# ScalarE's second transposes ahead of its third exponentials, and a norm's power inside the key sum, in a macaron block of two expert layers around causal attention

### What does this kernel compute?

```python
x = x + 0.5 * ffn(layernorm(x), Wr, Wi, Wo)     # 8 experts, the 2 best by softmax(x @ Wr)
x = x + attn(layernorm(x), W_qkv, W_o)          # 16 heads of 64, causal, RoPE on 32 of the 64
x = x + 0.5 * ffn(layernorm(x), Wr, Wi, Wo)

# attn
scores = where(causal, -inf, Q @ K.T) / sqrt(64)
out = softmax(scores) @ V
return out @ W_o
```

### What was edited?

It has two parts. On ScalarE, `copy_pt` of unit 1's first head is issued before the exponentials of unit 2 in all 16 pairs, no longer behind them. For the attention norm of batch 1, GpSimd issues the power (`roots` of place "b") between product and sum of the key rotation, no longer behind the sum, and VectorE applies the norm in a new place "n", ahead of `normalise`, no longer in "e" behind it. Other entries of place "b" hold no S, so `roots` issues an instruction there only in pair 5 of batch 0. No instruction is added or taken away.

```diff
-    (5, 'e'): [('A', 1)],
+    (5, 'n'): [('A', 1)],
 }
@@ ScalarE, body
                             run(extras(p, "post", first, last), b, first)
+                            copy_pt(b, 0, p, 1, (0,))
                             exps(b, p, 2)
-                            copy_pt(b, 0, p, 1, (0,))
                             run(extras(p, "end", first, last), b, first)
@@ VectorE, body
                             run(extras(p, "post", first, last), b)
+                            own(b, p, "n", first, last)
                             if started:
                                 normalise(b, sh, pp, first)
@@ GpSimd, sum_rotated
-                    def sum_rotated(b, sh, p, n):
+                    def sum_rotated(b, sh, p, n, between=lambda: None):
                         pool.tensor_tensor(rot[:, r, n + 1, :], rot[:, r, n + 1, :], tables[:, n + 1, :], ALU.mult
                                            ).then_inc(sin_done, 1)
+
+                        between()
 
                         pool.wait_ge(sin_done, sums(k, n) - 2)
@@ GpSimd, body
-                                sum_rotated(b, nsh, pn, 2)
+                                sum_rotated(b, nsh, pn, 2, lambda: roots(b, p, "b", first, last))
                             for n in LOWER_WEIGHTS.get(p, ()) if first else ():
                                 lower_weights(n)
-                            roots(b, p, "bcd", first, last)
+                            if not (started and more):
+                                roots(b, p, "b", first, last)
+                            roots(b, p, "cd", first, last)
```

### What does the profiler show before the change?

One profiled execution on the slowest core, in us unless ns is written; L12 is line 12 of the kernel. 1 busy time (PEld: TensorE's weight loads), 2 busy tenths in 40 slices (PEclk: granted clock), 3 DMA queues, 4 the chain that ended last, 5 costly groups with the idle time before them and its releaser, 6 DMA issues.

```text
span 257.7 us, 4465 instructions; the slowest of 8 cores (255.6 to 257.7 us)
## 1 busy us (share of the span) xinstructions
PE 235.8 (92%) x1418; PEld 157.9 (61%) x1418; DVE 184.9 (72%) x629; ACT 158.5 (62%) x488; POOL 125.7 (49%) x124
## 2 busy tenths in 40 slices
PE   7699996799999999989999999989999979999980
PEld 6488754467556757645765665555757646666760
DVE  3398589686996777976866469678486984753596
ACT  1248128468766464777668766876665758582733
POOL 2126448594669567837071609073452430404754
PEclk9999999999999999999999999999999999999997
DMA  5991000000000000000000000000000000000011
GB/s 81 304 325 53 0 0 1 0 3 1 0 4 0 0 3 1 1 3 0 3 0 0 1 3 1 0 3 0 0 4 0 0 3 1 0 4 0 0 41 41
DMA packets 4326, 5.69 MB, mean 22 GB/s; under 512 B 592, under 2 KB 2896, under 8 KB 4176
## 3 DMA queue, kind: packets, MB, share of 16 engines
q1 hardware_dynamic: 3744, 5.22, 7.1%
q10 hardware_dynamic: 560, 0.20, 0.3%
HBM read 4.89 MB, written 0.52 MB: 21 GB/s over the span
## 4 chain that ended last, share of the span: by engine, by line
PE 65%; DVE 17%; ACT 5%; POOL 4%; issue 4%; DMA 3%; SPq 0%; DVEq 0%; POOLq 0%; ACTq 0%
PE banks L498 14%; PE banks L532 11%; PE banks L512 11%; PE banks L393 5%; PE banks L565 5%; DVE probs L1097 4%; PE banks L386 3%; DMA probsT<-in_L_ffn_Wo_dram 3%; DVE rot L1057 3%; PE banks L474 3%; PE banks L387 3%; PE banks L388 3%; ACT probs L752 3%; PE banks L478 2%; PE banks L475 2%
## 5 line engine op out<-in xcount | busy, mean ns | idle before, releaser
L752 ACT ACTIVATE probs<-probs,negmax 128x512 f32<-128x512 f32 (+3 forms) x128 | 70.5, 554 | 27.4 <-DVE negmax L1097 27.4
L1097 DVE CUSTOM_DVE_ANT_0 probs<-banks,causal 128x512 f32<-128x512 f32 (+3 forms) x128 | 56.2, 485 | 34.9 <-PE banks L498 34.8
L1263 POOL TENSOR_TENSOR rot<-rot,tables 128x512 f32<-128x512 f32 x30 | 38.8, 1292 | 60.5 <-DVE rot L1057 59.3
L764 ACT ACTIVATE probsT<-banks 128x512 f32<-128x512 f32 (+3 forms) x128 | 47.4, 431 | 29.9 <-PE banks L512 29.8
L512 PEld LDWEIGHTS banks<-ident,probs 128*128 128x128 f32 x320 | 34.9, 141 | 29.4 <-issue 16.2
L498 PE MATMUL banks<-rot 64*128 64x512 f32 (+3 forms) x256 | 47.2, 467 | 4.6 <-ACT probsT L764 4.6
L512 PE MATMUL banks<-ident,probs 128*128 128x128 f32 x320 | 46.3, 280 | 0.0
L1267 POOL TENSOR_TENSOR rot<-rot 128x512 f32<-128x512 f32 x30 | 38.5, 1283 | 2.4
L532 PE MATMUL banks<-probsT,V 128*64 128x128 f32 (+3 forms) x256 | 38.2, 439 | 0.3 <-ACT probsT L764 0.2
L498 PEld LDWEIGHTS banks<-rot 64*128 64x128 f32 x256 | 20.8, 185 | 21.4 <-ACT probsT L764 8.8
L752 ACT ACTIVATION_READ_ACCUMULATOR probs<-probs,negmax 128x1 f32 x128 | 24.2, 189 | 0.0
(11 more groups left out here) (103 smaller groups left out, 338.5 us busy)
## 6 DMA issues: line engine op xcount, KB each, us to landing
wn<-in_L_attn_W_qkv_dram SPq DMA_DIRECT2D x1, 1024.0 KB, 8.5
probsT<-in_L_ffn_Wi_dram SPq DMA_DIRECT2D x2, 256.0 KB, 5.3
probsT<-in_L_ffn_Wo_dram SPq DMA_DIRECT2D x2, 256.0 KB, 6.6
wn<-in_L_attn_W_qkv_dram SPq DMA_DIRECT2D x1, 512.0 KB, 10.9
WoT<-in_L_attn_W_o_dram SPq DMA_DIRECT2D x1, 512.0 KB, 11.3
tables<-in_cos_q_dram SPq DMA_DIRECT2D x1, 256.0 KB, 8.3
tables<-in_sin_q_dram SPq DMA_DIRECT2D x1, 256.0 KB, 8.5
tables<-in_cos_k_dram SPq DMA_DIRECT2D x1, 256.0 KB, 8.7
```

What stands on the lines that cost most here:

```text
L752: ex = act.activation(probs[:, a, cols], probs[:, a, cols], ACT.Exp, scale=-1.0, bias=negmax[:, a, i:i + 1], accum_out=den[:, p % 2, i, a: ...
L764: cp = act.activation(probsT[:, a, 0:i + 1, i * P:(i + 1) * P], of.rearrange("p (j c) -> p j c", c=P), ACT.Copy)
L1097: mx = dve.tensor_tensor_reduce(probs[:, a, cols], unit_bank(pair, u, a)[:, at:at + (i + 1) * P], causal[:, S - (i + 1) * P:S], -1.0, 3e38 ...
L1263: pool.tensor_tensor(rot[:, r, n + 1, :], rot[:, r, n + 1, :], tables[:, n + 1, :], ALU.mult).then_inc(sin_done, 1)
```

### What were the times without the change?

| what | value |
|---|---|
| median of 3 runs | 261.87 us (261.1 to 573.91) |
| the profiled execution, its own time | 259.5 us |
| its span on the slowest core | 257.7 us |
| span of the eight cores | 255.6 to 257.7 us |
| TensorE busy | 235.8 us, 92% |
| VectorE busy | 184.9 us, 72% |
| ScalarE busy | 158.5 us, 62% |
| GpSimd busy | 125.7 us, 49% |
| granted TensorE clock | 0.990 to 0.995 of full speed |

### What was expected?

TensorE bounds the kernel, so its gaps can be won: five gains less a 0.07 us cost give 3.20 us, taking 261.87 to 258.67, stated as 258.6 us (chance 0.52), range 256.8 to 261.4.

### Faster or slower?

Change in run time: -1.3%.

The changed kernel takes 256.61 us (median of 4 runs, 255.78 to 257.89) against 261.56 before (median of 4). The ratio of its runs to those of before is 0.9873, 95% interval 0.9827 to 0.9919: 1.3% less, some 3.3 us. The profiled execution fell from 259.5 to 256.27 us, by 3.2. The two medians of the first measurement lie further apart, by 4.95 us, and the one of before still counts the stray run of 573.91; I go by the ratios and by the profiled executions. The forecast was 258.6 us and a reduction of 3.2. The level that I had taken for the kernel before, 261.87, was high (eleven later runs of it have a median of 259.43), so that the median after stands 0.2 us under the low end of the range, while the difference, by ratio and profile, is as forecast.

What follows compares the result with a forecast made beforehand.

Steps and rivals of the forecast that it cites:

- TensorE keeps the pace: Whole kernel: TensorE is busy 235.8 of 257.7 us, so only its gaps can be won without taking work away.
- The slower rival: `invert` holds VectorE at all 15 seams, since exponentials end 0.60 us later per pair: 267.7 us; chance 0.03.
- the one with VectorE in front: Rival: VectorE, not TensorE, decides when a pair is over; gain 1.43 us, so 260.4; chance 0.24.
- Batch 0, pair 2 to 3: Seam where scores are allowed at 72.63, before TensorE's own work ends; the whole gap goes, gain 0.61 us.
- Batch 1, pair 2 to 3: Seam where scores are allowed at 173.49 instead of 174.43; gain 0.94 us, 0.31 stays as a gap.
- Batch 1, pair 5 to 6: Seam where the copy fits ScalarE's idle time; exponentials of unit 1 and third scores come earlier, gain 1.13 us.
- Batch 1, pair 1: Seam to pair 2: the series before V's copy, which T2 awaits, begins earlier; gain 0.29 of 0.60 us.
- The norm: Batch 0, pair 5: applications start 0.91 us earlier; gain 0.30 if GpSimd's sum holds the first, otherwise 0.91.
- the row of L912: Sister line of the norm's applications, 278 ns as a rule, at most 1295 beside GpSimd; basis for the held case.
- The costs: Later exponentials are covered everywhere except at the end of batch 1, where 0.07 us is lost once.
- The sum: All terms together: 0.61 + 0.94 + 1.13 + 0.29 + 0.30 - 0.07 = 3.20 us gained.

Runs made afterwards that it cites:

- e1: Kernel before with only ScalarE's order changed, the norm as before; execution 257.41 us beside 259.87 for the kernel before.
- e8: Changed kernel with both heads' second copies ahead of the third exponentials; execution 260.13 us beside 261.45 for the kernel before.
- e7: Changed kernel with VectorE's expert product of batch 1, pair 5 behind pair 6's first maxima; pair 6 takes 11.11 us, not 11.22.
- e10: Changed kernel with GpSimd's key rotation waiting for VectorE's gates in two pairs; pair 3 of batch 0 13.87 us, pair 6 of batch 1 10.93.
- e2: Changed kernel with ScalarE's old order, so the norm's change alone; pair 5 of batch 0 takes 11.59 us, nothing else changes.
- e4: Changed kernel with GpSimd's key sum in batch 0, pair 5 waiting until the norm is applied; pair 5 takes 10.94 us.
- e9: Changed kernel with the copy between the two heads' third exponentials; 1.7 to 2.2 us more than the changed kernel over all pairs.
- e11: Changed kernel with three GpSimd waits and ScalarE's old order in two pairs; 254.59 us, ratio 0.9811 to the kernel before.
- e5: Changed kernel with the norm applied ahead of `normalise` but the power behind GpSimd's key sum; pair 5 of batch 0 takes 11.87 us.
- e6: Changed kernel with ScalarE's old order in batch 0, pair 1 and batch 1, pair 7; pair 1 takes 12.02 us against 12.07.
- c1: Changed kernel measured again, unaltered; 256.65 us, ratio 0.9885 to the kernel before.

### Why was the prediction right, and where not?

- **TensorE keeps the pace, and its gaps are what can be won.** Shown: every term arrives in e1, and e8 makes `invert` wait 21.5 us with next to no loss at the seams that have cover. The slower rival and the one with VectorE in front both fall. The argument against the slower one was weaker than it reads, though: its 1.45 us are the mean of 24 waits, not what every pair has. e8 is what shows the room.
- **Batch 0, pair 2 to 3: 0.61 forecast, 0.69 measured.** The gap went as forecast; the other 0.08 us are not explained. But the forecast let VectorE's lateness at this seam cost TensorE nothing, and read only the maxima behind the expert product, not the PSUM bank that it empties. On a core where GpSimd wins the tie this costs 1.28 us. That step was missing.
- **Batch 1, pair 2 to 3: 0.94 forecast, 0.85 measured.** The terms that were off are the time from the first transpose to the copy, 0.70 for 0.63, and from the copy to the scores, 0.80 for 0.77.
- **Batch 1, pair 5 to 6: 1.13 forecast, 1.41 measured** (1.70 won, 0.29 given back in pair 6). No gap stands before the first scores and a new one before the third, of 0.19 where I named 0.5. In the kernel before the first scores begin at 210.42 and the exponentials of unit 1 at 214.37; its third scores:

```profile
217.22 0.70 PE L498 MATMUL banks<-rot 64*128 64x256 f32 x4
```

In the kernel after, first scores, exponentials of unit 1 and third scores:

```profile
206.75 1.13 PE L498 MATMUL banks<-rot 64*128 64x512 f32 x4
...
211.25 0.60 ACT L752 ACTIVATE probs<-probs,negmax 128x384 f32<-128x384 f32 x1
...
213.84 0.70 PE L498 MATMUL banks<-rot 64*128 64x256 f32 x4 [0.19 <-ACT probsT L764]
```

  The exponentials came out right: 211.25 - 206.75 = 4.50 us behind the first scores, forecast 213.24 - 208.80 = 4.44. The step that was off is the last one, that the third scores move by as much. Before, they followed the first scores by 217.22 - 210.42 = 6.80 with no idle time of TensorE noted ahead of them, so the chain through ScalarE had some slack; now they follow by 7.09, so that the exponentials' delay of 0.55 (4.50 against 3.95) makes 0.29. The cause of this delay was put on the expert product; e7 and e10 show a third of it there, and that the gates, held by GpSimd's rotation, decide.
- **Batch 1, pair 1: 0.29 forecast, 0.23 measured**, with the gap before T2 at 0.37.
- **The norm: 0.30 forecast, 0.27 measured** (e2), held as the row of L912 said. The Trainium skill, "SBUF — State Buffer", section "Who interferes with whom", has the later of the two blocked for the whole instruction; the first L918 agrees (held until the sum's end), and in e4, with the sum out of the way, the term is 0.92, as the forecast had it with 0.91, of which 0.15 come back in the next pair.
- **The costs: 0.07 forecast, 0.05 and 0.12 measured**, the first in pair 1 of batch 0, where I had cover; there ScalarE's copies of V and the logits follow. I had also missed 0.10 won in pair 7 of batch 0.
- **The sum** came out because small misses cancelled: 3.20 against 3.39 without the collision and 2.1 with it; the metric takes the slowest of eight cores, so most executions pay some of it.

### What carries over to other kernels?

When an engine stands idle in front of an instruction because of someone else, put there whatever another engine is waiting for; the full move won 1.20 us more at one seam than the half one (e9), 0.91 with the pair behind it, since it used that idle time. Follow each operation that gets later not only to its readers but to the buffer that it frees. Where two engines that hold each other up start in the same instant on some cores, fix the order with a wait, and look at what the waiting engine then meets (e4, e10): the faster version here differs from the changed kernel by waits and order alone. And read more than one core: a single one shows only one outcome of the tie.

### What did the hardware show that I had not expected?

- Two operations that begin together on VectorE and GpSimd (their starts in the trace within 0.01 us) go now one way, now the other, by core and by execution: 0.19 or 1.31 us for the same 128x32 product. In the kernels with ScalarE's order changed in full, or in all pairs but two, and neither e10's nor e11's waits (after, e1, e4, e5, e7, e6, c1), 38 of 56 profiled cores had the tie in batch 0, pair 2, and 16 of them lost it (e8, which moves both copies, had one such tie and lost none). Before, in e2 and in e9, 20 of 24 had it there and none lost. The change is not what makes a loss possible, as 4 of the same 24 lost the tie of batch 1, pair 5. Why it is never lost at the first place in those three is open; nothing was run on it.
- A held VectorE instruction need not be large: in the rows here the length of the wait is about the rest of GpSimd's 1.27 us, whatever the held one costs by itself (0.19, 0.34 or 0.43).
- The intervals repeat to some 0.03 us across cores, chips and executions; with them a single profile resolves effects of 0.05 us, where the total of a run scatters by 2.
